# Residual additions of a macaron Mamba block, moved from VectorE into TensorE's accumulation

### What does this kernel compute?

```python
def ffn(x):                      # inputs and weights quantized in blocks of 16 (FP4 grid)
    gate = fp4_linear(x, w_gate); y = fp4_linear(x, w_up)     # 128 -> 352
    return fp4_linear(silu(gate) * y, w_down)                 # 352 -> 128
def mamba(x):
    xi, z = split(x @ in_proj_w.T)                            # 2 x 256
    xc = silu(causal_conv4(xi) + conv_b)
    dt = softplus(xp[..., :1] @ dt_proj_w.T + dt_proj_b)      # xp = xc @ x_proj_w.T, also gives B, C
    h[t] = exp(dt * A) * h[t-1] + dt * xc * B                 # 256 channels x 16 states
    return ((h[t] . C) + xc * D) * silu(z) @ out_proj_w.T
x = x + 0.5 * ffn(layernorm(x))      # gives x1
x = x + mamba(layernorm(x))          # gives x2
x = x + 0.5 * ffn(layernorm(x))      # gives yo
```

### What was edited?

TensorE adds each residual as one more product into the same accumulation: `x1` with the identity into the output projection's bank, `fx` with twice the identity into the down projection's bank (the factor 0.5 comes with the copy out). ScalarE copies the three results out of PSUM; VectorE's three additions are gone. A constant `two_ident` is set up once.

```diff
+        two_ident = sb("two_ident", [P, P])
@@ scalar engine, iteration
                     for q in range(NF):
                         hidden_piece(k, q)
+                if k.tail:
+                    act.wait_ge(S["o_ps"], tails(i))
+                    nc.scalar.copy(fx[n][:, TS:NT, :], g_ps[:, 0:TS * DM].rearrange("p (t d) -> p t d", d=DM)
+                                   ).then_inc(S["x2_ok"], 1)
                 dA(k, 6, 0)
                 dA(k, 6, 1)
+                if k.end:
+                    ea, eb = k.end
+                    act.wait_ge(S["down_ps"], feeds(i - 3))
+                    if ea == 0:
+                        last = nc.scalar.activation(x1[(n + 2) % RING][:], f_ps[:, 0:TS, :], ACT.Copy, scale=0.5)
+                    if eb == NT:
+                        wait_past(act, "y_out", 16 * (i - 5))
+                        last = nc.scalar.activation(yo[n % 2][:], f_ps[:, TS:NT, :], ACT.Copy, scale=0.5)
+                    last.then_inc(S["f_res"], 1)
@@ vector engine, iteration
                 scan_state(k, 6, 0)
                 dBx_chunk(k, 7)
-                if k.tail:
-                    dve.wait_ge(S["o_ps"], tails(i))
-                    nc.vector.tensor_tensor(fx[n][:, TS:NT, :], g_ps[:, 0:TS * DM].rearrange("p (t d) -> p t d", d=DM),
-                                            x1[(n - 1) % RING][:], ALU.add).then_inc(S["x2_ok"], 1)
-                if k.end:
-                    ea, eb = k.end
-                    dve.wait_ge(S["down_ps"], feeds(i - 3))
-                    if eb == NT:
-                        wait_past(dve, "y_out", 16 * (i - 5))
-                        last = nc.vector.scalar_tensor_tensor(yo[n % 2][:], f_ps[:, TS:NT, :], 0.5,
-                                                              fx[(n - 3) % RING][:, TS:NT, :], ALU.mult, ALU.add)
-                    if ea == 0:
-                        last = nc.vector.scalar_tensor_tensor(x1[(n + 2) % RING][:], f_ps[:, 0:TS, :], 0.5,
-                                                              fx[(n - 3) % RING][:, 0:TS, :], ALU.mult, ALU.add)
-                    last.then_inc(S["f_res"], 1)
                 scan_state(k, 6, 1)
@@ tensor engine, iteration, output projection
                         for hh in range(NH):
-                            last = nc.tensor.matmul(g_ps[:, t * DM:(t + 1) * DM], y3T[:, hh, t * P:(t + 1) * P],
-                                                    opT[:, hh, :], start=(hh == 0), stop=(hh == NH - 1))
+                            nc.tensor.matmul(g_ps[:, t * DM:(t + 1) * DM], y3T[:, hh, t * P:(t + 1) * P],
+                                             opT[:, hh, :], start=(hh == 0), stop=False)
+                        last = nc.tensor.matmul(g_ps[:, t * DM:(t + 1) * DM], ident[:], x1[(k.n - 1) % RING][:, t, :],
+                                                start=False, stop=True)
@@ tensor engine, iteration, down projection
                         for q, (_, rows) in enumerate(FCH):
-                            last = nc.tensor.matmul(f_ps[:, t, :], hqT[0:rows, q, t * P:(t + 1) * P], wdT[0:rows, q, :],
-                                                    start=(q == 0), stop=(q == NF - 1))
+                            nc.tensor.matmul(f_ps[:, t, :], hqT[0:rows, q, t * P:(t + 1) * P], wdT[0:rows, q, :],
+                                             start=(q == 0), stop=False)
+                        last = nc.tensor.matmul(f_ps[:, t, :], two_ident[:], fx[(k.n - 3) % RING][:, t, :],
+                                                start=False, stop=True)
```

More of the change, by code:

```diff
@@ L655, in weights @@
                 nc.vector.tensor_scalar(minus_ident[:], ident[:], -1.0, None, ALU.mult).then_inc(S["dtw_ok"], 1)
+                nc.vector.tensor_scalar(two_ident[:], ident[:], 2.0, None, ALU.mult).then_inc(S["dtw_ok"], 1)
                 dve.wait_ge(S["wt_sb"], NH)
@@ L860, in others @@
                 pe.wait_ge(S["wt_sb"], TURNED)
-                pe.wait_ge(S["dtw_ok"], NH + 2)
+                pe.wait_ge(S["dtw_ok"], NH + 3)
             def sum_states(k, c):
```

### What did one profiled run look like?

The page is one execution under the profiler, slowest core; times in us unless marked ns, Lnnn a source line. Parts: engine busy times, 40 slices in busy tenths (PEclk is TensorE's granted clock), DMA queues, the critical chain, the costliest instruction groups (busy, mean ns, idle before and its releaser), DMA issues. The chain is left out here.

```text
span 805.8 us, 9317 instructions
## 1 busy us (share of the span) xinstructions
PE 581.8 (72%) x2903; PEld 444.9 (55%) x2903; DVE 719.3 (89%) x1031; ACT 524.9 (65%) x1159; POOL 564.2 (70%) x382
## 2 busy tenths in 40 slices
PE   2577777778676768586787777785878868766565
PEld 1254556656564657465665556574756646556443
DVE  7334989999999999999999999999999999989733
ACT  3545767677767666767767676768676667664443
POOL 4331869686868687877778687778787787767532
PEclk9968878889898979899898989798989989787766
DMA  3005142333231513233322315132233224330000
GB/s 82 1 7 184 56 144 99 118 100 119 87 131 55 170 53 123 101 107 118 105 68 89 135 54 168 54 118 100 107 112 107 76 79 146 112 118 15 7 7 20
DMA packets 30060, 73.54 MB, mean 91 GB/s; under 512 B 3291, under 2 KB 13628, under 8 KB 30012
## 3 DMA queue, kind: packets, MB, share of 16 engines
q1 hardware_dynamic: 29024, 72.53, 26.9%
q10 hardware_dynamic: 988, 0.43, 0.2%
HBM read 70.33 MB, written 2.62 MB: 91 GB/s over the span
## 5 line engine op out<-in xcount | busy, mean ns | idle before, releaser
L368 POOL TENSOR_TENSOR hC<-hs,BC 128x1024 f32<-128x1024 f32 x128 | 359.6, 2809 | 30.0 <-DVE hs L711 29.3
L711 DVE TENSOR_TENSOR_SCAN hs<-dA_ps,dBx 128x512 f32<-128x512 f32 x176 | 211.4, 1209 | 6.0 <-ACT dA_ps L463 5.7
L463 ACT ACTIVATE dA_ps<-dt,negA 128x255 f32<-128x255 f32 x352 | 151.8, 467 | 53.5 <-DVE hs L711 53.2
L878 PE MATMUL y_ps<-ident,hC 128*128 128x128 f32 x1024 | 146.2, 290 | 16.3 <-POOL hC L368 16.1
L691 DVE TENSOR_TENSOR dBx<-BC,dtx_ps 128x1024 f32<-128x1024 f32 x128 | 152.8, 1194 | 0.0
L878 PEld LDWEIGHTS y_ps<-ident,hC 128*128 128x128 f32 x1024 | 127.4, 151 | 30.2 <-POOL hC L368 20.7
L711 DVE TENSOR_TENSOR_SCAN hs<-dA_sb,dBx 128x512 f32<-128x512 f32 x80 | 110.0, 1407 | 0.0
L892 PE MATMUL f_ps<-wguT,xqT 128*128 128x352 f32 x64 | 35.8, 651 | 62.5 <-ACT xc L521 62.5
L360 POOL TENSOR_TENSOR x_xn<-x_q,x_sc 128x256 f32<-128x256 f32 (+1 forms) x22 | 18.2, 829 | 80.6 <-DVE x_q L617 80.6
L899 PE MATMUL f_ps<-ident,h_xn 128*128 128x128 f32 (+1 forms) x128 | 24.6, 303 | 63.8 <-ACT hqT L498 50.9
L920 PE MATMUL a_ps<-nT,inT 128*128 128x256 f32 x256 | 70.4, 437 | 0.0
(11 more groups left out here) (144 smaller groups left out, 1194.3 us busy)
## 6 DMA issues: line engine op xcount, KB each, us to landing
BC<-bc_rows SPq DMA_DIRECT2D x64, 1024.0 KB, 6.0
fx<-in_L_attn_x_dram SPq DMA_DIRECT2D x16, 128.0 KB, 2.1
out_dram<-yo SPq DMA_DIRECT2D x16, 128.0 KB, 1.9
bc_rows<-bc SPq DMA_DIRECT2D x16, 32.0 KB, 1.5
in_raw<-in_L_attn_in_proj_w_dram ACTq DMA_DIRECT2D x1, 256.0 KB
sg<-in_L_ffn_w_down_dram SPq DMA_DIRECT2D x1, 176.0 KB, 4.0
sg<-in_L_ffn_w_gate_dram SPq DMA_DIRECT2D x1, 128.0 KB, 3.6
sg<-in_L_ffn_w_up_dram SPq DMA_DIRECT2D x1, 128.0 KB, 3.9
```

The lines of the kernel that those rows point to most:

```text
L368: nc.gpsimd.tensor_tensor(hC[b][:], hs[b][:], C.unsqueeze(2).to_broadcast([P, CN, NH, L]), ALU.mult).then_inc(S["hC_ok"], 1)
L463: last = nc.scalar.activation(dst[:, hh, 1:L], dt[p][:, hh, 1:L], ACT.Exp, scale=negA[:, hh, s:s + 1])
L711: nc.vector.tensor_tensor_scan(hs[s][:, j].rearrange(flat), dA.rearrange(flat), dBx[c % 2][:, j].rearrange(flat), 0.0, ALU.mult, ALU.add). ...
L878: last = nc.tensor.matmul(y_ps[:, t, hh * P:(hh + 1) * P], hC[c % RING][:, j, hh, t * P:(t + 1) * P], ident[:], is_transpose=True, start=F ...
```

### How fast was the old version?

| | |
|---|---|
| time, median of 3 runs | 808.61 us (808.39 to 808.85) |
| the profiled execution | 807.56 us, its span 805.8 us |
| mean granted TensorE clock | 0.852 of full speed |
| VectorE (DVE) busy | 719.3 us, 89% |
| TensorE (PE) busy | 581.8 us, 72% |
| GpSimd (POOL) busy | 564.2 us, 70% |
| ScalarE (ACT) busy | 524.9 us, 65% |

### Faster or slower?

New time over old: 1.0055, so slower.

The changed kernel takes 812.06 us (median of 7 runs, 810.3 to 813.0) against 807.57 us before (7 runs, 806.0 to 808.9): a ratio of 1.0055, 95% interval 1.0041 to 1.0070. It is 4.5 us slower. The profiled execution took 812.06 us, its span 810.3 us.

The account below looks back on a forecast made before the run. The prediction took a TensorE and ScalarE chain, as long as VectorE's own work, to close the loop. Added down products, 9 us in full iterations and 3 at the ends, less 1 for slack, gave 11 us more: 820 us, range 811 to 826.

Parts of the forecast that it names:

- right in sign: Whole kernel: the change was forecast to make it slower, by 11 us, with chance 0.83.
- 1 us off for slack: Sum over iterations: about 1 us of the added product time goes into slack where VectorE had set the pace.
- TensorE and ScalarE close a loop as long as VectorE's own work: Full iteration: VectorE's scan already waits 0.43 us for ScalarE's dA, so relief of 1.0 us only makes it wait.
- the chain: Loop from VectorE's scan through ScalarE's xc, TensorE's projections and x_xn turning, ScalarE's copy and dA to the next scan.
- the down projection's four products cost 0.9 us on the chain in a full iteration: Down projection, four tiles: four added products are 8 matmul instructions at 0.11 to 0.12 us each, 0.9 us.
- this adds up over the ten full iterations, 9 us: Ten iterations with four tiles: each pays 0.9 us for added down products, 9 us together.
- the prediction said about 2: VectorE in an iteration: it finishes 1.0 us sooner and then waits about 2 us for dA.
- the products of the output projection are free: Output projection: added products fall into the 2.71 us in which TensorE waits and cost nothing.
- the short iterations at the ends cost 5 us at most, of which 3 count: Twelve two-tile iterations at either end: 0.45 us each for added down products, 5 us, of which 3 counted.
- ScalarE's copies, which the prediction put off the chain: ScalarE's copies of the results: they sit where it waits for scans or for TensorE, so off the chain.
- The way to the other side: VectorE alone sets the pace: some 14 iterations shorten by up to 1.0 us each, 795 us; chance of faster 0.10.

### Why was the prediction wrong in size and right in sign?

The prediction was 820 us: 9 us for the added down products in ten full iterations (those with four tiles of tokens in the down projection), 3 us for the twelve short ones at the two ends (two tiles), and 1 us off for slack. Measured were 812.06 against 807.57 us. That this lies inside the range of 811 to 826 us is luck: the 9 us came out as 0.2, and the ends, in the trace, as 4.3 and not 3.

- **That TensorE and ScalarE close a loop as long as VectorE's own work, so that relieving VectorE brings little** held. With ScalarE's copies in place of VectorE's additions and no added product, the relief alone gave a ratio of 0.9985. But the chain was not the only limit: with TensorE's wait ahead of its gate and up projections filled with idle products in the kernel before, those projections became faster, VectorE ran a full iteration without a wait, and that still took 44.4 us, as before. Two limits stood level.
- **That the down projection's four products cost 0.9 us on the chain in a full iteration** held as a leg: from the last turning of the hidden state to the turning of x_xn (the input of the next FFN) it went from 8.42 to 9.32 us.
- **That this adds up over the ten full iterations, 9 us, of which only 1 us goes into slack,** is the step that failed. They took 441.6 us against 441.4. VectorE, once it waits for the chain (1.5 us in the iteration that was read; the prediction said about 2), lets GpSimd get ahead, and its first rounding operation on the hidden state no longer collides with GpSimd's product with C: 23.0 to 17.1 us over the ten iterations, so 5.9 us back. TensorE's clock gave the rest: gate and up took 6.7 us less, with more of it at 2.4 GHz, and the down projection 3.2 us more than its products, net 3.5 us. Why the clock moved that way is open; with the relief but no added products gate and up took 3.2 us more than before, not less. With the products alone, VectorE still adding, the kernel took 817.0 us, 9.7 us more; the relief's worth is the 5 us between that and 812.1, where without the products it was worth 1.2 us.
- **That the products of the output projection are free** held: the output projection's residual alone, moved to TensorE and ScalarE, made the kernel 0.4% faster, 804.6 us.
- **That the short iterations at the ends cost 5 us at most, of which 3 count,** was too low. Ahead of the first scan the trace lost 2.2 us and from the last iteration of scans on 3.4, 5.6 in all; five more short iterations between, where VectorE scans, gave 1.3 back. Ahead of the first scan and behind the last TensorE often works at 1.2 GHz (mean granted clock 0.71 of full speed from 30 to 81 us and 0.73 from 755 to 800 us in the changed kernel), where the two products take 0.86 us and not 0.45 (a row of one such product shows 0.64 us there, 0.39 in the middle; in sequence they stand 0.43 and 0.22 us apart). VectorE waits there in any case (busy for 16 of 51 us and 18 of 45), so that nothing is paid back. And ScalarE's copies, which the prediction put off the chain, are on it there: the copy of yo stood ahead of the h_m activation and held it and VectorE's rounding back by about 0.75 us.
- **The main cause of the 4.5 us** is the down projection's residual in those twelve short iterations. With only them put back to VectorE, the rest of the change left as it was, the kernel took 804.2 us, a ratio of 0.9967 (0.9946 to 0.9988) instead of 1.0055. Not all of those 7 us is the work of the products: in the one stretch at the end that was read row by row, gate and up alone took 2.3 us longer at the lower clock. The added down products do not explain that part: the same stretch took 5.1 us in the kernel with the output projection's residual alone, 4.9 in the changed kernel, and 2.6 in the changed kernel with idle products in TensorE's wait ahead of gate and up. How much of the 7 us is clock from run to run is open.
- **The way to the other side, that VectorE alone sets the pace and 12 us or more are won,** did not happen: relief alone was worth 0.15%.

### What carries over to other kernels?

Where two chains close a loop at the same length, neither relief of the one nor work added to the other shows in full: read what each engine does with its new wait, since a collision that goes or a clock that rises pays a good part back. Price the filling and draining iterations by their own rows, not by those of the steady state: no other chain hides an added operation there, the clock may be lower, and an engine with a fixed order hands on each new wait to what stands behind it. A change that is even in the middle and loses at the ends can be kept for the middle alone.

### What did the runs show of the hardware?

- TensorE's stretch at 1.2 GHz came back in nearly every full iteration behind one of its waits, and moved when one was filled: with the wait ahead of gate and up filled, that leg of the changed kernel fell from 57.8 to 49.1 us over ten iterations, and the down leg rose from 97.9 to 105.9. The sum hardly moved (441.6 to 440.7). Mean clock over the span rose from 0.853 to 0.879 of full speed with that, for 0.5% of time.
- VectorE's first rounding operation (h_q, from h_m and h_xn, both in SBUF) took 1.62 us clear of GpSimd's product with C (hC, also from SBUF) and up to 2.61 us when it began within it. Where they met it ended 1.5 us after GpSimd's, as if it had waited for it: 414.03 and 415.52 in the kernel before; in the kernel before with TensorE's wait filled, hC ended at 458.48 and h_q at 459.97. In all ten full iterations of the kernel before, h_q began 1.23 to 1.82 us after hC and ended 1.47 to 1.49 us after hC's end, so that an earlier start won nothing. GpSimd's row with the wait filled, start and duration:

```profile
456.13 2.35 POOL L368 TENSOR_TENSOR hC<-hs,BC 128x1024 f32<-128x1024 f32 x1
```

- The Trainium skill, "SBUF — State Buffer", section "Summary: rules for kernel authors", says of such a pair that the second to issue "fully blocks" until the first finishes; the 1.5 us from the end of hC to the end of h_q agrees with that.
